# Attention scores: three rounded products of 128 columns for one in full precision

### Which function is being tuned?

```python
x = L0_attn_u                                   # (4, 256, 512)
...
q = jnp.einsum('bsd,de->bse', hidden_states, wq).reshape(B, S, H, DQ)
kv = jnp.einsum('bsd,de->bse', hidden_states, wkv)
k = kv[..., :H * DN].reshape(B, S, H, DN)
v = kv[..., H * DN:H * (DN + DV)].reshape(B, S, H, DV)
scale = DQ ** (-0.5)
scores = jnp.einsum('bqhd,bkhd->bhqk', q[..., :DN], k) * scale      # DN = 128
causal = jnp.tril(jnp.ones((S, S), dtype=bool))
scores = jnp.where(causal[None, None], scores, NEG_INF)
probs = jax.nn.softmax(scores, axis=-1)
attn = jnp.einsum('bhqk,bkhd->bqhd', probs, v).reshape(B, S, H * DV)
return jnp.einsum('bse,ed->bsd', attn, wo)
```

### What does the change do?

The first block of scores is computed from the high and low parts, by three products of 128 columns with the helper `matmul3`, after the products of the second block. `s_done` is raised by the last of them. `q_full` and `k_full` go, and so does the ScalarE copy that filled them. `qT_hi` and `qT_lo` now hold all 256 tokens of a batch in place of the last 128, so that their evacuation is 512 columns wide.

```diff
@@ evacuated
-        two, cols = slice(2 * half, 2 * half + 2), slice(half * HALF, (half + 1) * HALF)
-        tiles = bank.rearrange("p (b r n) -> p b r n", b=2, r=2)
+        cols = slice(half * HALF, (half + 1) * HALF)
         if i in (P2, P3):
-            return (tiles[:, :, 1], qT_hi[:, two], qT_lo[:, two]), (tiles[:, :, 0], q_full[:, two])
-        return (bank, kT_hi[:, cols], kT_lo[:, cols]), (tiles[:, :, 0], k_full[:, two])
+            return bank, qT_hi[:, cols], qT_lo[:, cols]
+        return bank, kT_hi[:, cols], kT_lo[:, cols]
@@ qk_evac_hi
-        (src, hi, _), (src_full, full) = evacuated(g, h, i)
+        src, hi, _ = evacuated(g, h, i)
...
-        nc.scalar.activation(full, src_full, ACT.Copy)
         nc.scalar.activation(hi, src, ACT.Copy).then_inc(qk_hi_done, 1)
@@ tensor_program, step S
-                    keys = slice(b * SEQ, (b + 1) * SEQ)
-
-                    nc.tensor.matmul(banks[:, S + n % 2, 0:P], q_full[:, b], k_full[:, b], start=True, stop=True)
-                    scores = banks[:, S + n % 2, 2 * P:4 * P]
-                    nc.tensor.matmul(scores, qT_hi[:, b], kT_hi[:, keys], start=True, stop=False)
-                    by_lo = [(qT_lo[:, b], kT_hi[:, keys]), (qT_hi[:, b], kT_lo[:, keys])]
+                    keys, early = slice(b * SEQ, (b + 1) * SEQ), slice(b * SEQ, b * SEQ + P)
+                    late = slice(b * SEQ + P, (b + 1) * SEQ)
+
+                    scores, first_scores = banks[:, S + n % 2, 2 * P:4 * P], banks[:, S + n % 2, 0:P]
+                    nc.tensor.matmul(scores, qT_hi[:, late], kT_hi[:, keys], start=True, stop=False)
+                    by_lo = [(qT_lo[:, late], kT_hi[:, keys]), (qT_hi[:, late], kT_lo[:, keys])]
                     first, second = by_lo if b < 2 else by_lo[::-1]
                     nc.tensor.matmul(scores, *first, start=False, stop=False)
                     if b % 2 == 0:
                         pe.wait_ge(mix_done, mixes(g, h, C12_LO if b else C21_LO))
-                    nc.tensor.matmul(scores, *second, start=False, stop=True).then_inc(s_done, 1)
+                    nc.tensor.matmul(scores, *second, start=False, stop=True)
+                    matmul3(nc, first_scores, qT_hi[:, early], qT_lo[:, early], kT_hi[:, early], kT_lo[:, early],
+                            True, True).then_inc(s_done, 1)
@@ the helper, unchanged
 def matmul3(nc, out, w_hi, w_lo, x_hi, x_lo, first, last):
     nc.tensor.matmul(out, w_hi, x_hi, start=first, stop=False)
     nc.tensor.matmul(out, w_hi, x_lo, start=False, stop=False)
     return nc.tensor.matmul(out, w_lo, x_hi, start=False, stop=last)
```

More of the change, by code:

```diff
@@ L1417, in attention @@
     v_hi, v_lo, v_full, oT_hi, oT_lo, wo_hi, wo_lo, v_rest = late_sb
-    (tT_hi, tT_lo, qT_hi, qT_lo, kT_hi, kT_lo, q_full, k_full, u2, u3, wqk_stage, form_hi, form_lo, s1, vf_hi, vf_lo,
+    (tT_hi, tT_lo, qT_hi, qT_lo, kT_hi, kT_lo, u2, u3, wqk_stage, form_hi, form_lo, s1, vf_hi, vf_lo,
      wvo_stage, mask) = lasting_sb
@@ L1843, in qk_evac_hi @@
             act.wait_ge(s_done, g * PAIRS + h * BATCH - (2 if i in (P2, P4) else 0))
-        nc.scalar.activation(full, src_full, ACT.Copy)
         nc.scalar.activation(hi, src, ACT.Copy).then_inc(qk_hi_done, 1)
     def qk_evac_lo(dve, g, steps, h, i):
-        (src, hi, lo), _ = evacuated(g, h, i)
+        src, hi, lo = evacuated(g, h, i)
         dve.wait_ge(qk_hi_done, g * (4 * GH) + 4 * h + EVACUATED.index(i) + 1)
@@ L2284, in build @@
             (b1,) = place(mixing, ("b1", [P, TH, 2 * P], F32))
-        lasting_sb = tT_sb + place(ctx, *split("qT", [P, BATCH, P]), *split("kT", [P, TOK]),
-                           ("q_full", [P, BATCH, P], F32), ("k_full", [P, BATCH, P], F32), ("u2", [P, HALF], F32),
+        lasting_sb = tT_sb + place(ctx, *split("qT", [P, TOK]), *split("kT", [P, TOK]), ("u2", [P, HALF], F32),
                            ("u3", [P, HALF], F32), ("wqk_stage", [P, RING, 2, KD, DH], F32),
```

### Where does the old version spend its time?

How to read it: one execution, slowest core, us unless ns; L and a number is a source line. 1 busy time by engine, 2 the same in 40 slices (tenths; PEclk the granted TensorE clock), 3 DMA queues, 4 the chain that set the end, 5 groups by cost and what they waited for, 6 DMA issues and landing times.

```text
span 1051.7 us, 19733 instructions
## 1 busy us (share of the span) xinstructions
PE 1045.8 (99%) x6025; PEld 918.2 (87%) x6025; DVE 804.2 (76%) x1959; ACT 542.2 (52%) x1573; POOL 753.0 (72%) x1030
## 2 busy tenths in 40 slices
PE   9999999999999999999999999999999999999998
PEld 8888878899898898888988898889888889888987
DVE  6588974467778777887788778878887787788785
ACT  4544320132665655556555556555656555655663
POOL 4787567897957975897498659857884897589821
PEclk9999999999999999999999999999999999999999
DMA  5111242210232434344334333433444244334422
GB/s 166 55 44 58 90 136 76 71 46 20 78 93 74 129 103 108 87 121 118 84 106 121 105 91 104 136 104 83 111 118 117 73 129 109 108 83 121 114 60 80
DMA packets 108120, 100.67 MB, mean 96 GB/s; under 512 B 72688, under 2 KB 88240, under 8 KB 107888
## 3 DMA queue, kind: packets, MB, share of 16 engines
q1 hardware_dynamic: 107728, 98.89, 33.1%
q10 hardware_dynamic: 288, 0.52, 0.1%
HBM read 74.26 MB, written 25.10 MB: 94 GB/s over the span
## 4 chain that ended last, share of the span: by engine, by line
PE 95%; POOL 3%; DVE 1%; DMA 0%; issue 0%; ACT 0%; SPq 0%; POOLq 0%; DVEq 0%; ACTq 0%
PE banks L197 26%; PE banks L198 26%; PE banks L199 26%; PE banks L2172 3%; PE banks L2204 3%; PE banks L2180 2%; PE banks L2207 1%; PE banks L2174 1%; PE banks L2203 1%; PE banks L2177 1%; PE banks L2202 1%; POOL acc L545 1%; PE banks L1188 1%; POOL form_lo L1723 1%; DMA acc<-in_x 0%
## 5 line engine op out<-in xcount | busy, mean ns | idle before, releaser
L1723 POOL TENSOR_TENSOR form_lo<-wqk_stage,form_hi 128x256 fp32r<-128x256 f32 x192 | 144.3, 752 | 16.0
L2068 ACT ACTIVATE prob<-prob,inv 128x128 f32<-128x128 f32 (+1 forms) x256 | 102.8, 449 | 85.0 <-DVE inv L2101 84.9
L2062 ACT ACTIVATE prob<-prob,top 128x128 f32<-128x128 f32 (+1 forms) x256 | 114.3, 450 | 46.3 <-DVE top L2095 45.6
L1777 POOL TENSOR_SCALAR vf_hi<-wvo_stage 128x512 fp32r<-128x512 f32 (+1 forms) x48 | 27.8, 579 | 108.9 <-DMA wvo_stage<-in_w_v 79.7
L197 PE MATMUL banks<-tT_hi,form_hi 128*128 128x512 f32 x256 | 101.5, 397 | 0.0
L198 PE MATMUL banks<-tT_lo,form_hi 128*128 128x512 f32 x256 | 100.5, 393 | 0.0
L199 PE MATMUL banks<-tT_hi,form_lo 128*128 128x512 f32 x256 | 100.3, 392 | 0.0
L2113 DVE TENSOR_TENSOR acc<-acc,banks 128x512 f32<-128x512 f32 x129 | 86.5, 673 | 15.6 <-PE banks L199 14.5
L2095 DVE CUSTOM_DVE_ANT_0 prob<-banks,mask 128x128 f32<-128x128 f32 (+1 forms) x256 | 80.8, 352 | 18.6 <-PE banks L2180 6.7
L197 PE MATMUL banks<-wo_hi,oT_hi 128*128 128x512 f32 x240 | 94.3, 393 | 0.0
L198 PE MATMUL banks<-wo_lo,oT_hi 128*128 128x512 f32 x240 | 94.1, 392 | 0.0
(11 more groups left out here) (358 smaller groups left out, 3642.5 us busy)
## 6 DMA issues: line engine op xcount, KB each, us to landing
bounce<-probT SPq DMA_DIRECT2D x117, 192.0 KB, 2.2
pT<-bounce SPq DMA_DIRECT2D x468, 48.0 KB, 1.9
wqk_stage<-in_w_qk SPq DMA_DIRECT2D x32, 512.0 KB, 4.1
wvo_stage<-in_w_v SPq DMA_DIRECT2D x34, 256.0 KB, 2.9
wvo_stage<-in_w_o SPq DMA_DIRECT2D x32, 256.0 KB, 2.8
wd_stage<-in_w_down SPq DMA_DIRECT2D x22, 256.0 KB, 2.7
gu_stage<-in_w_gu SPq DMA_DIRECT2D x10, 512.0 KB, 3.5
out<-acc SPq DMA_DIRECT2D x7, 256.0 KB, 2.0
```

Source lines behind the costliest of these rows:

```text
L1723: nc.gpsimd.tensor_tensor(form_lo[:, part], src[:, :], as_f32(form_hi[:, part]), ALU.subtract).then_inc(form_ready, 1)
L2062: ins = nc.scalar.activation(pr, pr, ACT.Exp, bias=top[:, n % 2, r:r + 1], scale=-1.0, accum_out=total[:, n % 2, r:r + 1])
L2068: ins = nc.scalar.activation(pr, pr, ACT.Copy, scale=inv[:, n % 2, r:r + 1])
```

### What were the times without the change?

| | before |
|---|---|
| time, median of 2 runs | 1054.38 us (1054.14 to 1054.61) |
| profiled execution: its own time, its span | 1053.7 us, 1051.7 us |
| the chain of work that ended last | TensorE 95% of the span |
| of it, line 2172 (full-precision scores) | 3% |
| of it, lines 2174, 2177, 2180 (rounded scores) | 1%, 1%, 2% |
| ScalarE copies `k_full`, line 1844 | 64 of 382 ns, 24.5 us in all |
| granted clock of TensorE | full in all 40 slices |

### Faster or slower?

The kernel now needs 1.2% more time.

The changed kernel takes 1067.07 us (median of 2 runs, 1066.31 to 1067.84) against 1054.38 us: a ratio of 1.0123, with a 95% interval from 1.0107 to 1.0140, so 11 to 15 us more. The profiled execution took 1067.84 us with a span of 1066.1 us, 14.4 us more than the span before.

The account below looks back on a forecast made before the run. The prediction took TensorE to bound the kernel: three narrow products at 0.345 us a block, 0.12 more than before, add 15.5 us over 128 pairs, and the rest adds nothing, giving 1070 us, range 1053 to 1113.

Parts of the forecast that it names:

- That TensorE sets the time: Whole kernel: TensorE is busy 99% of the span, so the change costs what it adds to its stream, times 128 pairs.
- The main cause: First block of scores: each rounded product of 128 columns costs about 0.115 us, too short to hide its weight load.
- The evidence for it: Profile before: full-precision passes and three transposes of 128 columns take 0.11 us each, read as the price of new weights.
- The sum: First block of scores: 3 x 0.115 = 0.345 us, 0.12 more than before, times 128 pairs: 15.5 us more.
- That the rest of the change adds nothing: Dropped copies, wider evacuations, narrow products last: ScalarE (52% busy) and VectorE (76%) lie off the path; nothing added.
- The rival prices: Narrow products: full-precision rate per column gives 1110 us, columns alone 1050 us; slower by over 2% had chance 0.40.
- That a rounded product under 256 columns runs at the rate of a full-precision one: Narrow products: 0.22 us each, block 0.66, 56 us later, 1110 us; slower by over 2% had chance 0.40.
- That only columns count: Narrow products: some 0.06 us each, block 0.19 us, kernel 4 us earlier at 1050 us; no chance of its own given.

### Why was the prediction right?

Predicted were 1070 us, and 1067.07 were measured. The kernel became slower because the three narrow rounded products, with the wait that they leave to the product behind them, take 0.335 us of TensorE where the full-precision product took 0.22.

**That TensorE sets the time**, so that the change costs what it adds to TensorE's stream in each of the 128 pairs of a head and a batch, held. TensorE is busy 99% of the span before and after, and its busy time grew by 14.6 us where the span grew by 14.4. ScalarE's instructions fell from 1573 to 1445 and its busy time by 19 us, and nothing of that came back as time.

**The main cause** was predicted as this: a rounded product of 128 columns costs 0.11 to 0.12 us, about twice what its columns need, as it is too short to hide the load of the next weights. The runs show it. In the trace of the changed kernel, between narrow products the loads follow each other at 0.11 us; the first product of the block has a record of 0.22 us, the next two of 0.28 and 0.27 us, and the product behind the block is stretched by 0.05 us. With the narrow products cut to 64 moving columns the kernel took 1067.28 us, no less than with 128. With 256 columns it took 1071.75 us, where the price of the columns alone would have added 21 us. With all 128 columns but only 64 columns of weights the three products followed each other at 0.06 us and the kernel took 1057.57 us. The Trainium skill, TensorE: Matmul & The Clock Gate, section LDWEIGHTS (loading the stationary operand), states that a load takes its columns divided by 1.2, in ns. By that formula 107 ns for 128 columns and 53 for 64 are estimates; the traces agree, with 0.11 us between the starts of full loads and 0.06 us between those of half ones, where the columns set the pace.

**The evidence for it** was weaker than the prediction took it to be, and that it led to the right price is in part luck. The prediction read the price of a load from the passes of the full-precision product and from three transposes, 0.11 us each. But in the kernel before, a full-precision pass takes that long by its columns alone. Timeline of TensorE in the kernel before, four full-precision products of 512 columns, two passes each:

```profile
142.31 3.59 PE L1376 MATMUL banks<-tab,s 128*128 128x512 f32 x8
```

The last record is 0.59 us long, so the eight begin over 3.00 us, 0.43 us apart. Wide as they are, they hide their loads, and a quarter of that is 0.11 us for 128 columns. The full-precision passes could therefore not tell a price of the load from a price of the columns, nor is it known which of the two sets the transposes. Only the changed kernel's trace and the runs with other widths of the narrow products told them apart.

**The sum** was three times 0.115 us against 0.22 us, 0.12 us a pair, 15.5 us in 128 pairs. The trace has 0.116 us a pair, 14.9 us in the score products and the product behind each block of them. The price does not fall evenly: the first narrow product costs 0.06 us, for its load hid behind 256 columns, the next two 0.11 each, and 0.05 us lands in the record of whatever product comes next. The timed medians have 12.7 us (11 to 15 by the interval), so the sum is somewhat high against them.

**That the rest of the change adds nothing** was this prediction's weak step. With the whole change kept, but for one full-precision product in place of the three narrow ones, the kernel took 1056.51 us, 1.2 to 3.1 us above the kernel before. So the wider evacuations, the order in the step and its later end cost about 2 us on a stream of the old length; the ScalarE copies were gone in that run too and won nothing that shows. What part of it each of them has was not tried. The trace of that run gives hints: the score products behind the wait for the low keys, for which the prediction added nothing, take 0.9 us more than before (0.6 in the changed kernel), and 1.0 us lies before the products that read the low part of the probabilities, which VectorE writes, and VectorE is busy 19 us more. The narrow products alone then make 10.6 us of the 12.7. The prediction had 15.5 for them and nothing for the rest, so it was too high in one term and too low in the other, and that the total came as close as it did is partly luck. The parts don't add up as independent prices either: the stream outside the score steps takes 946.4 us before and 945.9 after, but 949.0 us with the full-precision product put back, and 948.1 with two of the narrow products left out. Part of what a shorter stream of TensorE wins comes back elsewhere. Leaving out two narrow products of 0.11 us should have saved 29 us: 27.5 us went from the score products and the product behind them, 2.2 came back in the rest of the stream, the profiled executions differ by 25.3 and the medians by 24. Half of the 2.2 us lies before products that read what VectorE writes; for the other half the cause is open.

**The rival prices** fell. That a rounded product under 256 columns runs at the rate of a full-precision one (1110 us) would need 0.22 us for each; they take 0.06 and 0.11. That only columns count (1050 us) is refuted by the run with 64 columns: by that rule it had to be 12 us faster, and it was no faster.

### What carries over to other kernels?

In these traces a rounded product on TensorE costs the larger of its columns and the load of the next weights. That load is 0.11 us for 128 weight columns, so a product of 64 or 128 columns costs nearly what one of 256 does (0.11 us against 0.12). Before a full-precision product is split in three rounded ones, count the weight loads beside the columns. At 128 columns two passes took 0.22 us and three rounded products 0.335. At 256 columns three rounded ones took 0.36 and hid their loads, and two full-precision passes would take 0.43, an estimate from the passes of 512 columns at 0.43 us each; there the split should win, which no run here tried. A change that shortens the stream of an engine that is busy 99% of the span gives a part of it back elsewhere in the stream: 2.2 of 27.5 us with two narrow products left out, 2.6 of 12.9 with half of the weight columns, 3.1 of 14.1 with the full-precision product put back.

### What did the hardware show that was not expected?

A product that waits for its weights has a start at the usual time and a longer record, and nothing is booked as idle: 0.28 us against 0.22 us at the same size. The busy share of 99% hides such waits; they can be read from the mean length of one shape in two places, or from the distance between ends. The waits also move: with 64 columns in place of 128 in the narrow products, the record of the 256-column product behind them grew from 0.33 to 0.36 us, so that the shorter products ended up costing the same.
